# Graph attention on one core: run limits loaded a lap ahead in one transfer, and another order in a lap's first group

**Profile.** One profiled execution on the slowest core, in us unless ns is written; L12 is line 12 of the kernel. 1 busy time (PEld: TensorE's weight loads), 2 busy tenths in 40 slices (PEclk: granted clock), 3 DMA queues, 4 the chain that ended last, 5 costly groups with the idle time before them and its releaser, 6 DMA issues. The chain is left out here.

```text
span 2709.9 us, 54225 instructions
## 1 busy us (share of the span) xinstructions
PE 2121.0 (78%) x10289; PEld 1519.4 (56%) x10290; DVE 1809.9 (67%) x3928; ACT 1385.1 (51%) x3512; POOL 1598.8 (59%) x1694
## 2 busy tenths in 40 slices
PE   8956998998998998999699998566667556665564
PEld 4524666665665665666588887344445444444443
DVE  5666888887887887888589998444544444444443
ACT  2214666666666666666455554344444444444443
POOL 0016777776776776776011111777777777777774
PEclk9967999999999999999899999678877887778777
DMA  4427777877777777776101111333333433333332
GB/s 146 150 75 221 246 239 237 245 238 215 235 240 217 236 231 228 229 235 211 57 32 39 35 37 40 98 106 111 112 111 110 113 111 111 112 112 111 111 111 83
DMA packets 164079, 402.01 MB, mean 148 GB/s; under 512 B 44892, under 2 KB 66891, under 8 KB 163887
## 3 DMA queue, kind: packets, MB, share of 16 engines
q0 software_dynamic: 106496, 328.31, 40.5%
q1 hardware_dynamic: 57391, 71.42, 8.3%
HBM read 370.86 MB, written 28.72 MB: 147 GB/s over the span
## 5 line engine op out<-in xcount | busy, mean ns | idle before, releaser
L1098 POOL DMA_INDIRECT kv<-kv_rows,stage x832 | 786.9, 946 | 304.6 <-issue 239.8
L1655 POOL DMA_INDIRECT r_buf<-x_rows,r_stage x784 | 745.3, 951 | 243.3 <-issue 222.1
L1799 PE MATMUL ps_mean<-r_buf,nodes 128*128 x1664 | 558.6, 495 | 386.0 <-SPq L1598 288.5
L1799 PEld LDWEIGHTS ps_mean<-r_buf,nodes 128*128 128x128 f32 x1664 | 386.8, 243 | 539.7 <-issue 474.9
L1736 DVE TENSOR_TENSOR nodes<-nodes,ps_mean 128x256 f32 x832 | 350.2, 421 | 490.8 <-PE ps_mean L1799 389.3
L1436 PE MATMUL ps_sum<-kv,hot_m 128*128 128x265 f32 x1664 | 527.1, 411 | 44.0 <-DVE ps_sum L1323 33.9
L1154 ACT ACTIVATE nodes<-ps_sum x832 | 326.5, 392 | 327.2 <-PE ps_sum L1436 220.7
L1678 ACT ACTIVATE nodes<-iota_f,neg_loc 128x128 f32<-128x128 f32 x832 | 264.7, 389 | 304.1 <-PE ps_mean L1799 298.2
L1420 PE MATMUL ps_q<-nodes,hot_t 128*128 x2496 | 376.0, 284 | 40.8 <-issue 22.9
L1420 PEld LDWEIGHTS ps_q<-nodes,hot_t 128*128 128x128 bf16 x2496 | 242.8, 97 | 202.6 <-issue 114.0
L1230 DVE TENSOR_TENSOR kv<-kv,ps_q 128x512 f32<-128x512 f32 x416 | 273.7, 679 | 118.6 <-PE ps_q L1420 95.6
(11 more groups left out here) (251 smaller groups left out, 2334.5 us busy)
## 6 DMA issues: line engine op xcount, KB each, us to landing
loc_all<-loc_rows SPq DMA_DIRECT2D x52, 512.0 KB
kv<-kv_rows,stage POOLq DMA_INDIRECT x832
kv_rows<-kv_sb SPq DMA_DIRECT2D x10, 1280.0 KB, 5.7
r_buf<-x_rows,r_stage POOLq DMA_INDIRECT x784, 2.7
cut_in<-cut_rows SPq DMA_DIRECT2D x416, 8.1 KB
xt<-in_xT SPq DMA_DIRECT2D x10, 640.0 KB, 6.8
x_all<-in_x SPq DMA_DIRECT2D x24, 256.0 KB, 2.6
x_rows<-x_all POOLq DMA_DIRECT2D x24, 256.0 KB, 2.5
```

The lines of the kernel that those rows point to most:

```text
L1098: pool.indirect_dma_start(out=kv[:, place(par, g), j, 0:2 * F], out_offset=None, in_=e.kv_rows[:, :], in_offset=bass.IndirectOffsetOnAxis( ...
L1655: pool.indirect_dma_start(out=r_buf[:, at * F:(at + 1) * F], out_offset=None, in_=e.x1_rows[:, :], in_offset=bass.IndirectOffsetOnAxis(ap= ...
L1799: pe.matmul(ps_sum[:, g % 2, j, :], hot[:, g % 2, j, :], r_buf[:, bass.ds(at * F, F)], start=True, stop=True).then_inc(summed, 1)
```

**Starting point.**

- median of three runs: 2716.47 us
- the profiled execution, its time / its span: 2711.54 us / 2709.9 us
- busy: TensorE, VectorE, ScalarE, GpSimd: 2121.0, 1809.9, 1385.1, 1598.8 us
- 400 to 500 us (attention): TensorE, VectorE, ScalarE, GpSimd busy: 90.91, 82.87, 66.01, 75.63 us of 100
- sum of a tile (L1436), clearing its bank (L1399), each: 411 ns, 280 ns
- weighing a group (L1057), scoring it (L1238), multiplying one half of it, and both halves one after the other (L1230): 1.21 us, 1.21 us, 0.69 us, 1.27 us
- picks of a whole group, 12 matmuls (L1420), at 705.41 us: 1.78 us
- gathers, GpSimd (L1098): 208 to about 1280 us of the span

**Reference program.**

```python
q = (feat @ Wq).reshape(N, H, D)
k = (feat_c @ Wk).reshape(N, H, D)
v = (feat_c @ Wv).reshape(N, H, D)
e = jnp.einsum('ehd,ehd->eh', k[edge_src], q[edge_dst]) / np.sqrt(H * D)
m = jax.ops.segment_max(e, edge_dst, num_segments=N)
p = jnp.exp(e - m[edge_dst])
z = jax.ops.segment_sum(p, edge_dst, num_segments=N)
a = p / z[edge_dst]
msg = v[edge_src] * a[:, :, None]
ft2 = jax.ops.segment_sum(msg, edge_dst, num_segments=N)
rst = ft2.reshape(feat.shape) + feat
...
```

**Patch.** The run limits of a lap were loaded by eight transfers (one per head, each the same rows) into a double buffer, in the lap before their use and behind the load of `loc_all`. Now one transfer with a broadcast source loads them, and it stands one turn earlier, ahead of that load. VectorE's `multiply_half` for the second half of group 1 moves from the end of a turn to the next turn, behind `weigh_group` of group 0 and `bring_down`. TensorE's picks for group 2 of the lap after next move from the end of a turn to the next turn, behind the sums of its group 0.

```diff
@@ sync @@
+            def load_cut(i, par):
+
+                wait(sp, m_made, lap_no(i, par) - 1)
+                sp.dma_start(cut[:, par % 2, :],
+                             e.cut_rows[bass.ds(lap_no(i, par) * LAP, LAP), :].unsqueeze(0).to_broadcast(
+                                 [HEADS, LAP, P + 1])).then_inc(cut_in[par % 2], 16)
+
             def turn(i, par, left):
+                if left:
+                    load_cut(*following(i, par, 1))
                 if left > 1:
                     load_loc(*following(i, par, 2))
 
-                wait(sp, m_made, lap_no(i, par) - 1)
-                for h in range(HEADS):
-                    sp.dma_start(cut[h * LAP:(h + 1) * LAP, par % 2, :],
-                                 e.cut_rows[bass.ds(lap_no(i, par) * LAP, LAP), :]).then_inc(cut_in[par % 2], 16)
-
             load_loc(0, 0)
+            load_cut(0, 0)
             load_loc(0, 1)
             edge_laps(sp, turn)
@@ vector @@
             def own_ends(i, par):
...
-                dve.wait_ge(cut_in[par % 2], 16 * HEADS * (pair_no(i, par) + 1))
+                dve.wait_ge(cut_in[par % 2], 16 * (pair_no(i, par) + 1))
...
                 weigh_group(i, par, 0)
                 bring_down(i, par)
+                if left:
+                    multiply_half(*nxt, 1, 1)
                 for g in range(1, RING):
...
                 if left > 1:
                     multiply_half(*following(i, par, 2), 1, 0)
-                    multiply_half(*following(i, par, 2), 1, 1)
...
             take_maxima(0, 0)
-            multiply_half(0, 1, 1, 1)
             edge_laps(dve, turn)
@@ tensor @@
                     turn_hot(*ahead(i, par, g, 1))
                     sum_half(i, par, g, 1)
+                    if left and g == 0:
+                        pick_half(*ahead(i, par, g, PICK_AHEAD), 0)
+                        pick_half(*ahead(i, par, g, PICK_AHEAD), 1)
                 steer(i, par, last)
...
                 if left:
                     steer(*nxt, 0)
-                if left > 1:
-                    pick_half(*following(i, par, 2), 2, 0)
-                    pick_half(*following(i, par, 2), 2, 1)
...
             drop_nodes(0, 0)
-            pick_half(0, 1, 2, 0)
-            pick_half(0, 1, 2, 1)
             edge_laps(pe, turn)
```

**Estimate beforehand.** GpSimd's gathers were taken to bound the attention stage, the TensorE-VectorE chain close behind. 25 of the 33 us and 3 of the tail gave 2716 - 28 = 2688 us; it predicted 2689 us, between 2677 and 2708.

**Effect.** Change in run time: -0.37%.

The changed kernel takes 2705.44 us (median of nine runs, 2703.46 to 2713.05), beside 2716.47 us for the kernel before in its own nine runs. The ratio is 0.9963, with a 95% interval of 0.9949 to 0.9977: about 10 us faster, where 28 us were forecast. The time lies inside the range given; the forecast gain is almost three times the measured one.

The account below looks back on a forecast made before the run.

Parts of the forecast that it names:

- GpSimd as the floor, with about 33 us above it: Attention stage: 16 gathers pace a lap at 20.0 us; about 33 us is all the stage can lose to the chain.
- The wait for the run limits goes: VectorE's scans: nearly all of the 55.1 us wait over 38 laps was to go, 1.5 us off the lap.
- The new wait for picks, 2.0 us: VectorE, group 2: picks now come behind group 0's sums on TensorE, so some 2 us of wait come back.
- The lap of 19.7 us: Chain of TensorE and VectorE: 21.2 - 1.5 - 2.0 + 2.0 = 19.7 us a lap, just under GpSimd's 20.0.
- old wait for picks: VectorE before the first weighing: its 1.97 us wait for the second half of group 1 was to go.
- The two moves as a sum of nought: TensorE's and VectorE's moves in the lap: 2.0 us of wait taken away, 2.0 us coming back.
- The tail and the pauses: End of attention: 3 us gained as last laps start less late; a pause at each tenth lap takes some gain back.

**Why the prediction was right in direction and wrong in size.**

**Main cause.** The change gained 10 us and not 28 because its move on TensorE, group 2's picks behind the sums of a lap's first group, gave back most of what the load gained. With TensorE's old order put back and all else as changed, the kernel took 2682.9 us (ratio to the kernel before 0.9874) where the whole change took 2705.44 us (0.9963). With only the new load the kernel took 2686.16 us (0.988). So about 32 us were to be had from the load, and the new order as a whole took about 20 us of them away: it made the lap of TensorE and VectorE 20.2 us long, where the load alone has 19.7 us, and GpSimd's pace is 20.0 us.

**GpSimd as the floor, with about 33 us above it: right.** The prediction said that gathers pace a lap at 16 x 1.25 = 20.0 us, and that no more than 33 us and a little of the tail could be gained. The new load alone gained 32 us, and the new load with VectorE's move 36 us. In the first the chain of TensorE and VectorE has laps of 19.7 us and in the second of 19.2 us, and yet their times can't be told apart: VectorE waits 43.0 us for gathered rows in the second. From the first gather to the last one GpSimd took 1069.0 us before (208.63 to 1277.67) and 1063.0 us in the changed kernel (212.16 to 1275.17), but 1042.9 us with the load alone (209.59 to 1252.53) and 1040.6 us with VectorE's move added (208.27 to 1248.91). 831 steps of 1.25 us are 1038.8 us, so these two stand at the floor.

**The wait for the run limits goes: right, but over-sized.** It was 55.1 us before and is absent after. The prediction took 1.5 us off every lap for it, though it stood in 38 laps of 52. But the scans then wait for the turned scores, 27.2 us in all beside 7.6 us before, so a lap is spared (55.1 + 7.6 - 27.2) / 52 = 0.7 us. The cause named for it was half right: it is the lap's lead that takes it away, not the one transfer. With eight transfers asked for a lap ahead the kernel took 2685.23 us, with one 2686.16 us.

**The new wait for picks, 2.0 us: right in size.** Behind group 0's sums VectorE waited 1.76 us in one lap, and for picks 102.4 us over 51 waits in all, 2.0 us each. The sums themselves took 2.6 us (910.13 to 912.75), near the 2.8 us of the prediction, though that came by a wrong count: a tile is two matmuls of 0.41 us that overlap, not one.

**The lap of 19.7 us: wrong, and this is the step that failed.** The sum was 21.2 - 1.5 (run limits) - 2.0 (old wait for picks) + 2.0 (new wait for picks). Two of its terms were off and cancelled. The lap of 21.2 us was one of the slow ones, as eight laps from 692.46 us averaged 20.4 us; and the run limits were worth 0.7 us, not 1.5. 21.2 - 1.5 and 20.4 - 0.7 are both 19.7, and 19.7 us is the lap that the load alone has. That agreement is luck. What failed is the rest of the sum, the new order, which the prediction counted as nothing (-2.0 + 2.0): it made the lap 0.5 us longer, 20.2 us.

One lap of each kernel shows where the 0.5 us are. With the load alone, group 0 is weighed 8.41 us behind the lap's first scan (906.69 to 915.10), group 1 3.86 us later (918.96), and the next scan comes 7.42 us behind that (926.38). In the changed kernel the three stretches are 5.86, 6.98 and 7.40 us (902.15, 908.01, 914.99, 922.39). So the first is 2.55 us shorter: the wait of 1.93 us and a multiplication, about 0.6 us, are gone from it. The second is 3.12 us longer. The multiplication stands there now (0.6 us), and behind the scoring VectorE gets on 1.86 us later, as it waits for TensorE's late picks where it waited for nothing. The 0.66 us left are four short delays, which no row gives a reason for: VectorE's instructions start 0.1 to 0.2 us later behind one another at the first step of `bring_down`, at the moved multiplication, at the scoring behind it and after group 2's multiplications. The two waits did trade places, as predicted; the short delays came on top, and the prediction had no term for them.

The outcome hangs on these tenths. At 20.2 us the chain stays slower than GpSimd's 20.0 us, and can't make up for a pause at a tenth lap; at 19.7 us, as with the load alone, it is faster. Counted with the pauses, the 51 laps took 1060.0 us before, 1054.9 us in the changed kernel and 1030.1 us with the load alone.

**The two moves as a sum of nought: the wrong way to count them.** The prediction gave all of the gain to the load. VectorE's move by itself did no harm: with it added to the new load the chain's lap fell from 19.7 to 19.2 us. TensorE's move costs 1.0 us a lap on top of that (19.2 to 20.2). It isn't enough to put half of the picks back ahead: with that the kernel took 2720.18 us, as the first half delays the sums and the second is still behind them. In the changed kernel group 1 is weighed 5.1 us after the old sums are brought down; with TensorE's old order it is 3.1 us. With TensorE's move and the new load but without VectorE's move the kernel took 2885.32 us.

**Gains that don't add.** The new order without the new load took 2710.93 us (0.9969), and has no wait for the run limits either. Group 0's sums, and with them ScalarE's marks, on which SyncE's program waits, come sooner, so the old transfers start 9.15 us ahead of their scan instead of 7.58 us. The prediction didn't see that both parts remove the same wait.

**The tail and the pauses: wrong.** 3 us were to come from the tail, and none did: from the last gather's issue to the last sum it is 35.6 us before (1277.7 to 1313.3) and 36.6 us after (1275.2 to 1311.8). With the load alone it is 32.6 us (1252.5 to 1285.1), so there the 3 us came. The pause at each tenth lap, where the loop goes back, grew: the three laps with it averaged 25.8 us before and 27.2 us after, some 4 us lost. There VectorE waits up to 6.1 us for group 2's picks, behind sums that run at a granted clock of 0.50 after TensorE's idle time of 5.08 us. The new order lengthens these laps, not the load: they averaged 25.1 us with the new load alone, 26.7 us with the new order alone and 27.1 us with the new load and VectorE's move, in one profile of each. So 6 us of the 24.8 us by which the laps of the changed kernel exceed those with the load alone (1054.9 - 1030.1) lie in these three laps. By which hand-over VectorE's move lengthens them stays open.

**What to carry to other kernels.**

When two engines hand work to each other in turns, don't set waits removed against waits added; follow the last hand-over of each stretch, and ask what stands ahead of it in its engine's queue. Take a lap's length from many laps, not from one, when the outcome hangs on whether it lies above or below another engine's pace. A wait that trades places with another still leaves the short delays around it, so leave a margin for them. And try each part of a change alone: one part here was worth three times the whole.

**What the runs showed of the hardware.**

TensorE's clock turned a wait into a larger one. In the kernel with TensorE's move but not VectorE's, an idle time of 2.54 us in one lap was followed by a stretch at a granted clock of 0.51, the level of 1.2 GHz, in which a tile's sum took 1.25 us and not 0.71 us. All the sums of the group took 4.06 us and not the 2.62 us of the changed kernel, 1.4 us more a lap. From 900 to 1000 us its mean granted clock was 0.91. The laps were 23.9 us long, and the kernel 6% slower than before. The changed kernel, whose TensorE idles 1.07 us at most in the lap from 902 to 922 us, ran at 1.00 from 690 to 850 us. The Trainium skill, "TensorE: Matmul & The Clock Gate", Part 1, gives this clock two states, 1.2 and 2.4 GHz, and says that it is set by how busy TensorE has been recently. The trace agrees, with 0.51 behind the idle time (921.0 to 924.5 us) and 1.00 in the 10 us ahead of that stretch.
